# Two-layer graph attention on 8 cores: half of the probability tiles transposed on VectorE in 32x32 blocks and placed by transfers within SBUF

## The chip, the cores and the metric

One Trainium2 chip, all 8 of its cores. Each core runs the same program on its own two graphs of the sixteen and exchanges nothing with the others. The metric is the device time of the slowest core in microseconds; the median of the runs is quoted.

## What is computed

Two attention layers over graphs of 512 nodes with 384 features, 12 heads of 32. Cut to what matters:

```python
# layer 0: adj is added twice as bias, then output projection, residual, layer norm
q, k, v = x @ Wq.T, x @ Wk.T, x @ Wv.T + bv            # split into 12 heads of 32
scores = einsum('bqhd,bkhd->bhqk', q, k) * 384**-0.5 + (adj + adj)[:, None]
p = softmax(scores, axis=-1)                            # rows that are all zero count as masked
x = layernorm(x + einsum('bhqk,bkhd->bqhd', p, v) @ Wo.T + bo)
# layer 1: masked where adj <= 0, no output projection
scores = einsum('bhqd,bhkd->bhqk', q, k) / sqrt(32) + beta * adj[:, None]
scores = where(adj > 0, scores, -9e15)
x = layernorm(x + einsum('bhqk,bhkd->bhqd', softmax(scores), v))
```

Everything is float32. The score rows of a query lie on a partition with the 512 keys along the free side. The sum over keys needs the keys on the partitions, so each probability tile has to be transposed.

## The kernel before, in words

The program is written engine by engine, with semaphores by hand. A core works through four units in order: layer 0 graph 0, layer 0 graph 1, layer 1 graph 0, layer 1 graph 1. A unit has 48 slots, one for each tile of 128 queries by 512 keys of one head. Four slots, the four heads of a group on the same 128 queries, are a wave; eight slots, two waves, are a block (256 queries of four heads), so a unit has 6 blocks.

What a tile goes through, and where it stands in the code of before:

- `score` (TensorE, L695): the four score products of a wave, each into its own bank of `ps_s`. It is issued one wave ahead of the slot at hand, and each product waits until the tile of the wave before has left the bank (`maxed`).
- `maxima` (VectorE, L883): adds the bias, negates, writes `minus_s` to SBUF and keeps the row's extreme.
- `exponentials` (ScalarE, L799): the exponential in place (`probs` is the same memory as `minus_s`; there are two waves of it) with the row sum.
- `turn` (TensorE, L703): four transposes of 128x128 against an identity into one of the four `ps_work` banks.
- `turned_copy`: from that bank to `probsT`, on ScalarE (L808), or on VectorE (L914) for the 55 slots that the table `ON_DVE` lists.
- `weigh_values` (TensorE, L719): for a whole block, 16 products of `probsT` with the values. It stands at slot 4 of the next block (`WEIGH_AT`), and ScalarE copies its result out at slot 6 (`o_copy`, L820, `O_COPY_AT`). `probsT` has room for two blocks.

Beside the tiles there are jobs: the projections for the next heads and the next unit, output projection, normalisation (`SCHEDULES`, L608 for the products, L637, L662, L666 for transposes). They stand at fixed slots. TensorE does them between the turns, VectorE and ScalarE finish them one slot later. GpSimd prepares bias tiles, splits weights and adds rows. The four banks of `ps_work` are dealt out ahead of time to turned tiles, jobs and weighed blocks by `seats`. SyncE's queue issues all DMAs in the order in which they are written in `sp`: the weights and inputs at the start, `adj` two chunks at a time (`load_adj`), raw weights at the change of layer and the results (`store`). Each engine runs its instructions strictly in the order written, so an instruction that waits holds back all behind it on its engine.

## Time and profile before

| what | us |
|---|---|
| median of 3 runs (350.36 to 352.64) | 352.25 |
| the profiled execution, its own time | 352.45 |
| span of its slowest core (core 1), first to last instruction | 350.7 |
| spans of the 8 cores | 345.8 to 350.7 |

The span is what the stretches and shares of the profile divide. The execution's own time lies 1.75 us above it. The mean granted TensorE clock of the cores lies between 0.968 and 0.988 of full speed, and the medians of the two dies are 348.1 and 348.7 us.

### The profile page before, as it was taken

What the parts mean: (1) busy time and instruction counts of PE and PEld (TensorE: products, weight loads), DVE (VectorE), ACT (ScalarE), POOL (GpSimd) and SP (SyncE); (2) the same over time, 40 slices, a digit from 0 to 9 for tenths busy, and PEclk for the clock granted to TensorE, in tenths of its full rate; (3) what the DMA queues carried; (4) which work ended last, traced back from release to release, by engine and by line L of the source; (5) the groups of instructions that cost most, each with busy time, mean ns of one, the idle gap of its engine ahead of it and who ended that gap; (6) DMA issues with size and microseconds to landing.
All of it is one profiled execution on the core that took longest, in us unless ns stands there. A gap on an engine that the chain in (4) does not pass through costs nothing.

```text
span 350.7 us, 6952 instructions; the slowest of 8 cores (345.8 to 350.7 us)
## 1 busy us (share of the span) xinstructions
PE 320.6 (91%) x2424; PEld 217.4 (62%) x2424; DVE 214.9 (61%) x596; ACT 248.6 (71%) x604; POOL 107.3 (31%) x84
## 2 busy tenths in 40 slices
PE   1789999999998999969999899999999999999980
PEld 0438776667675758537786575854776656656550
DVE  2242546837447458797345856597345977676775
ACT  4246679986977894766786768588667797887760
POOL 0480059511213765184015224011302532100021
PEclk9999999999999999998999999999999999999996
DMA  6970007001020012010010200000001000010002
GB/s 176 225 207 28 3 1 240 3 0 62 3 68 0 8 62 69 2 62 2 0 62 0 64 0 2 0 2 1 2 1 62 2 0 3 1 63 28 2 3 90
DMA packets 10226, 14.08 MB, mean 40 GB/s; under 512 B 1488, under 2 KB 7376, under 8 KB 10192
## 3 DMA queue, kind: packets, MB, share of 16 engines
q1 hardware_dynamic: 10192, 13.64, 12.8%
q8 instruction: 20, 0.33, 0.4%
q14 instruction: 14, 0.11, 0.1%
HBM read 12.06 MB, written 1.57 MB: 39 GB/s over the span
## 4 chain that ended last, share of the span: by engine, by line
PE 78%; DVE 7%; issue 5%; ACT 3%; DMA 3%; POOL 2%; SPq 1%; POOLq 0%; DVEq 0%; ACTq 0%
PE ps_work L608 26%; PE ps_work L703 22%; PE ps_s L695 17%; PE ps_work L719 11%; DMA probsT<-in_L_gnn_Wv_dram 3%; DVE minus_s L883 2%; ACT minus_s L799 1%; DVE x_rows L967 1%; DVE probsT L914 1%; ACT probsT L808 1%; POOL v_sb L541 1%; PE ps_work L666 1%; POOL x_rows L518 1%; POOL scratch L530 1%; DVE live_row L901 0%
## 5 line engine op out<-in xcount | busy, mean ns | idle before, releaser
L883 DVE CUSTOM_DVE_ANT_0 minus_s<-ps_s,bias 128x512 f32<-128x512 f32 x192 | 125.5, 684 | 65.1 <-PE ps_s L695 48.4
L799 ACT ACTIVATE minus_s<-minus_s,minus_max 128x512 f32<-128x512 f32 x192 | 137.8, 720 | 12.1 <-DVE minus_max L883 11.9
L703 PEld LDWEIGHTS ps_work<-ident,minus_s 128*128 128x128 f32 x768 | 87.0, 142 | 53.0 <-issue 35.9
L808 ACT ACTIVATE probsT<-ps_work 128x512 f32<-128x512 f32 x137 | 81.7, 597 | 50.4 <-PE ps_work L703 50.0
L703 PE MATMUL ps_work<-ident,minus_s 128*128 128x128 f32 x768 | 110.5, 281 | 2.9 <-DVE probsT L914 1.3
L695 PE MATMUL ps_s<-k_sb,q_sb 32*128 32x512 f32 x384 | 75.6, 667 | 3.0 <-DVE minus_max L883 2.0
L914 DVE COPY probsT<-ps_work 128x512 f32<-128x512 f32 x55 | 37.8, 688 | 47.9 <-PE ps_work L703 47.9
L719 PE MATMUL ps_work<-probsT,v_sb 128*32 128x256 f32 x768 | 46.4, 382 | 0.8 <-issue 0.8
L695 PEld LDWEIGHTS ps_s<-k_sb,q_sb 32*128 32x128 f32 x384 | 23.9, 190 | 24.9 <-DVE minus_max L883 14.6
L799 ACT ACTIVATION_READ_ACCUMULATOR minus_s<-minus_s,minus_max 128x1 f32 x192 | 37.7, 196 | 0.0
L719 PEld LDWEIGHTS ps_work<-probsT,v_sb 128*32 128x32 f32 x768 | 22.7, 109 | 17.1 <-issue 4.7
L499 POOL TENSOR_SCALAR bias<-raw 128x512 f32<-128x512 f32 x8 | 15.4, 1923 | 54.9 <-DMA raw<-in_adj_dram 34.7
L541 POOL TENSOR_TENSOR v_sb<-scratch,bv_row 128x512 f32<-128x512 f32 x12 | 15.4, 1301 | 51.7 <-ACT scratch L774 28.9
L608 PE MATMUL ps_work<-xT_hi,w_hi 128*128 128x512 f32 x69 | 22.3, 432 | 1.8 <-ACT q_sb L785 1.7
L608 PE MATMUL ps_work<-xT_lo,w_hi 128*128 128x512 f32 x69 | 23.2, 419 | 0.0
L608 PE MATMUL ps_work<-xT_hi,w_lo 128*128 128x512 f32 x69 | 20.4, 405 | 0.0
L518 POOL TENSOR_TENSOR x_rows<-scratch,x_rows 128x384 f32<-128x384 f32 x6 | 6.0, 1003 | 43.9 <-DVE scratch L937 43.8
L497 POOL TENSOR_TENSOR bias<-raw 128x512 f32<-128x512 f32 x8 | 8.2, 1039 | 35.0 <-DVE minus_max L883 24.8
L883 DVE DVE_READ_ACCUMULATOR2_ANT minus_max<- 128x1 f32 x192 | 15.8, 82 | 0.0
L608 PE MATMUL ps_work<-w_lo,xT_hi 128*128 128x384 f32 x48 | 15.4, 376 | 0.0
L608 PEld LDWEIGHTS ps_work<-xT_hi,w_lo 128*128 128x128 f32 x69 | 13.4, 195 | 2.8
L608 PEld LDWEIGHTS ps_work<-xT_lo,w_hi 128*128 128x128 f32 x69 | 13.4, 195 | 2.7
(81 smaller groups left out, 292.2 us busy)
## 6 DMA issues: line engine op xcount, KB each, us to landing
raw<-in_adj_dram SPq DMA_DIRECT2D x8, 512.0 KB, 3.6
x_rows<-in_x_dram SPq DMA_DIRECT2D x2, 768.0 KB, 10.0
out_dram<-x_rows SPq DMA_DIRECT2D x8, 192.0 KB, 1.9
probsT<-in_x_turned_dram SPq DMA_DIRECT2D x3, 256.0 KB, 5.6
scratch<-in_x_turned_dram SPq DMA_DIRECT2D x1, 768.0 KB, 4.6
probsT<-in_L_gnn_Wv_dram SPq DMA_DIRECT2D x1, 576.0 KB, 9.5
x_rows<-in_L_gnn_Wo_dram SPq DMA_DIRECT2D x1, 576.0 KB, 8.0
raw<-in_L_gnn_Wv_dram SPq DMA_DIRECT2D x1, 576.0 KB, 4.6
```

Of the source, the lines that this page charges most:

```text
L497: pool.tensor_tensor(to, raw_rows, raw_rows, ALU.add).then_inc(bias_out.sem, 1)
L499: pool.tensor_scalar(to, raw_rows, 0.0, MASKED, ALU.is_le, ALU.mult).then_inc(bias_masked.sem, 1)
L518: pool.tensor_tensor(rows[:, c, :], out_rows[:, c, :], rows[:, c, :], ALU.add)\
L541: pool.tensor_tensor(v_sb[:, g], v_new[:, :, cols], bv_row[:, unit.layer, None, cols].to_broadcast([P, C, P]), ALU.add).then_inc(v_placed. ...
L608: mm = pe.matmul(ps, s(t), m(t), start=(k == 0), stop=(k == len(terms) - 1))
L695: pe.matmul(ps_s[:, h, :], q_sb[rows, g, P * c:P * c + P], k_sb[rows, g, :], start=True, stop=True, tile_position=(HD * h, 0)).then_inc(sc ...
L703: mm = pe.transpose(to[:, P * kc:P * kc + P], probs[:, t // GH % HELD, t % GH, P * kc:P * kc + P], ident[:])
L719: mm = pe.matmul(to[HD * h:HD * h + HD, HALF * half:HALF * half + HALF], v_sb[:, g, kc, HD * h:HD * h + HD], probsT[:, b % 2, h, kc, :], s ...
L799: act.activation(probs[:, t // GH % HELD, h, :], minus_s[:, t // GH % HELD, h, :], ACT.Exp, bias=minus_max[:, b % RING, c, h:h + 1], scale ...
L808: act.activation(probsT[:, b % 2, h, :, P * c:P * c + P], seat("t", unit, t).rearrange("p (c q) -> p c q", c=C), ACT.Copy).then_inc(turned ...
L883: dve.tensor_tensor_reduce(minus_s[:, t // GH % HELD, h, :], ps_s[:, h, :], bias[:, 2 * half + c, :], -1.0, BIG, ALU.add, ALU.min, minus_m ...
L914: dve.tensor_copy(probsT[:, b % 2, h, :, P * c:P * c + P], seat("t", unit, t).rearrange("p (c q) -> p c q", c=C)).then_inc(turned_out_dve. ...
```

## The change

Of each wave the first two tiles (`SWAPPED = 2`) are no longer turned by TensorE. VectorE transposes them within squares of 32 (`swap`, one instruction for a tile of 128x512) from `probs` to the new tile `swapped`. That puts every element on a right row inside its 32 partitions, and the squares are then brought to the partitions where they belong by 16 DMAs for each block, each moving 32 partitions by 2 KB from `swapped` to `probsT` (`move_block`, on SyncE's queue). The last block of the last unit is left as it was, so 92 of the 192 tiles go the new way, in 23 blocks with 368 DMAs. ScalarE copies all of the 100 tiles that TensorE still turns; `ON_DVE` is gone. `probsT` is laid out anew, so that what one DMA writes is contiguous: it is now written by ScalarE and read by TensorE in runs of 32 elements. `HEADS` permutes the heads of even waves to that end. The weighing moves from slot 4 to slot 5 and the copy of its result from 6 to 7. The plan of jobs is the same.

```diff
+HEADS = ((2, 3, 0, 1), (0, 1, 2, 3))
+SWAPPED = 2
+def swapped_on_dve(unit, t):
+    return t % GH < SWAPPED and not (is_last(unit) and t // (2 * GH) == BLOCKS - 1)
-WEIGH_AT = (4, 4, 4, 4)
-O_COPY_AT = 6
+WEIGH_AT = (5, 5, 5, 5)
+O_COPY_AT = 7
-        probsT = sb("probsT", [2, GH, C, HALF])
+        probsT = sb("probsT", [2, C, 2, GH, C, HD])
+        swapped = sb("swapped", [2, C, 2 * SWAPPED, C, HD])
...
+            def move_block(unit, b):
+                if is_last(unit) and b == BLOCKS - 1:
+                    return
+                sp.wait_ge(swap_out.sem, swap_out.at(unit, swaps_until(unit, 2 * GH * (b + 1))))
+                if o_ready.begun(unit, b - 1):
+                    sp.wait_ge(o_ready.sem, o_ready.at(unit, b - 1))
+                to = probsT[:, b % 2].rearrange("p a e h c q -> p a (e h c q)")
+                for a in range(C):
+                    for kq in range(C):
+                        sp.dma_start(to[HD * kq:HD * kq + HD, a, SWAPPED * P:3 * SWAPPED * P],
+                                     swapped[HD * a:HD * a + HD, b % 2, kq].rearrange("p h c q -> p (h c q)"))\
+                            .then_inc(moved[b % 2].sem, DMA)
...
 weigh_values (TensorE)
-                    for t in {copied_by_dve(unit, t): t for t in range(end - 2 * GH, end)}.values():
-                        pe.wait_ge(*turned_out(unit, t))
+                    pe.wait_ge(turned_out.sem, turned_out.at(unit, turns_until(unit, end)))
+                    if not (is_last(unit) and b == BLOCKS - 1):
+                        pe.wait_ge(moved[b % 2].sem, moved[b % 2].at(unit, C * C * DMA * (b // 2 + 1)))
...
-                                   v_sb[:, g, kc, HD * h:HD * h + HD], probsT[:, b % 2, h, kc, :],
+                                   v_sb[:, g, kc, HD * h:HD * h + HD],
+                                   probsT[:, b % 2, :, :, h, kc, :].rearrange("p a e q -> p e a q"),
...
 unit (TensorE)
-                    turn(own, slot)
+                    if not swapped_on_dve(own, slot):
+                        turn(own, slot)
...
-            def turned_copy(unit, t):
-                dve.tensor_copy(probsT[:, b % 2, h, :, P * c:P * c + P],
-                                seat("t", unit, t).rearrange("p (c q) -> p c q", c=C)).then_inc(turned_out_dve.sem, 1)
+            def swap(unit, t):
+                b, _, _, c, _ = place(t)
+                if t % (2 * GH) == 0 and moved[b % 2].begun(unit, C * C * DMA * (b // 2)):
+                    dve.wait_ge(moved[b % 2].sem, moved[b % 2].at(unit, C * C * DMA * (b // 2)))
+                dve.wait_ge(expd.sem, expd.at(unit, t + 1))
+                dve.transpose(swapped[:, b % 2, :, SWAPPED * c + t % GH].rearrange("p k c q -> p c k q"),
+                              probs[:, t // GH % HELD, t % GH, :].rearrange("p (c k q) -> p c k q", c=C, k=C))\
+                    .then_inc(swap_out.sem, 1)
...
 unit (VectorE)
+                    if slot % GH == 0:
+                        for t in range(slot, slot + GH):
+                            if swapped_on_dve(own, t):
+                                swap(own, t)
                     scoring = coming(slot, own, nxt)
                     if scoring is not None:
                         maxima(*scoring)
-                    if copied_by_dve(own, slot):
-                        turned_copy(own, slot)
```

What stands in a row now, at three places. TensorE in the last unit, between two weighings, where no job falls; first before (L703 turns, L695 scores, L719 weighs), then with the change (L723 turns, L715 scores, L740 weighs):

```order
L703 MATMUL ps_work<-ident,minus_s 128x128 x12
L695 MATMUL ps_s<-k_sb,q_sb 128x512 x4
L703 MATMUL ps_work<-ident,minus_s 128x128 x16
L695 MATMUL ps_s<-k_sb,q_sb 128x512 x4
L703 MATMUL ps_work<-ident,minus_s 128x128 x4
L719 MATMUL ps_work<-probsT,v_sb 32x256 x16
```

```order
L723 MATMUL ps_work<-ident,minus_s 128x128 x8
L715 MATMUL ps_s<-k_sb,q_sb 128x512 x4
L723 MATMUL ps_work<-ident,minus_s 128x128 x8
L715 MATMUL ps_s<-k_sb,q_sb 128x512 x4
L740 MATMUL ps_work<-probsT,v_sb 32x256 x16
```

32 transposes between two weighings become 16, and the weighing now comes straight behind a wave's scores.

VectorE at the same place of the last unit (ISA is the maxima instruction and its short read-out; L914 a copy of a turned tile, L897 and L920 the inverse of the sums); before, then with the change:

```order
L883 ISA minus_s,minus_max<-ps_s,bias 128x512 [waits scored]
L883 ISA minus_max 128x1
L914 COPY probsT<-ps_work 128x4x128 [waits turned,o_ready]
L883 ISA minus_s,minus_max<-ps_s,bias 128x512 [waits scored]
L883 ISA minus_max 128x1
L914 COPY probsT<-ps_work 128x4x128 [waits turned,o_ready]
```

```order
L920 RECIPROCAL rinv<-sums 128x2x4 [waits expd]
L937 STREAM_TRANSPOSE swapped<-minus_s 128x4x4x32 [waits expd] x2
L906 ISA minus_s,minus_max<-ps_s,bias 128x512 [waits scored]
L906 ISA minus_max 128x1
L906 ISA minus_s,minus_max<-ps_s,bias 128x512 [waits scored]
L906 ISA minus_max 128x1
```

The copies that stood between maxima and waited for TensorE's turns are gone; ahead of each wave's four maxima stand two transposes that wait for ScalarE's exponentials.

SyncE's queue in the last unit, with the change (L410 the moves, L398 the stores of the graph before):

```order
L410 DMA probsT<-swapped 32x512 [waits o_ready,swap_out]
L410 DMA probsT<-swapped 32x512 x15
L398 DMA out_dram<-x_rows 128x384 [waits normed] x4
L410 DMA probsT<-swapped 32x512 [waits o_ready,swap_out]
L410 DMA probsT<-swapped 32x512 x15
```

Where the queue of before held 28 rows in all, 23 groups of 16 short DMAs now stand between them, one group for each block.

## Rows read from the trace of the kernel before

**Rows 1.** The page: busy time and share by engine, then granted clock by slice.

```profile
PE 320.6 (91%) x2424; PEld 217.4 (62%) x2424; DVE 214.9 (61%) x596; ACT 248.6 (71%) x604; POOL 107.3 (31%) x84
PEclk9999999999999999998999999999999999999996
```

**Rows 2.** The page: the chain that ended last, by line.

```profile
PE ps_work L608 26%; PE ps_work L703 22%; PE ps_s L695 17%; PE ps_work L719 11%; DMA probsT<-in_L_gnn_Wv_dram 3%; DVE minus_s L883 2%; ACT minus_s L799 1%; DVE x_rows L967 1%; DVE probsT L914 1%; ACT probsT L808 1%; POOL v_sb L541 1%; PE ps_work L666 1%; POOL x_rows L518 1%; POOL scratch L530 1%; DVE live_row L901 0%
```

**Rows 3.** The page: costliest groups; busy us, mean ns of one, idle before, releaser.

```profile
L808 ACT ACTIVATE probsT<-ps_work 128x512 f32<-128x512 f32 x137 | 81.7, 597 | 50.4 <-PE ps_work L703 50.0
L914 DVE COPY probsT<-ps_work 128x512 f32<-128x512 f32 x55 | 37.8, 688 | 47.9 <-PE ps_work L703 47.9
```

**Rows 4.** Stretches: start:end, length, busy (count) of PE, PEld, DVE, ACT, POOL, clock, DMA.

```profile
48.81:326.91 278.10, 269.10 (x2102) 182.23 (x2101) 181.16 (x509) 214.28 (x527) 89.30 (x59) 0.99 0.09 28
84.92:97.05 12.13, 12.13 (x99) 8.26 (x98) 7.02 (x23) 9.65 (x25) 2.08 (x2) 1.00 0.11 30
228.14:238.30 10.16, 9.69 (x85) 5.71 (x84) 9.40 (x31) 8.65 (x22) 1.03 (x1) 1.00 0.01 2
```

**Rows 5.** The same view, of VectorE's copies alone (line L914).

```profile
84.92:97.05 12.13, 2.07 (x3) 1.00 0.11 30
228.14:238.30 10.16, 1.37 (x2) 1.00 0.01 2
```

**Rows 6.** Timeline of PE over one block without jobs: start, us, instructions.

```profile
316.63 1.93 PE L719 MATMUL ps_work<-probsT,v_sb 128*32 128x256 f32 x32
318.50 1.53 PE L703 MATMUL ps_work<-ident,minus_s 128*128 128x128 f32 x12
319.95 2.22 PE L695 MATMUL ps_s<-k_sb,q_sb 32*128 32x512 f32 x8
322.10 1.97 PE L703 MATMUL ps_work<-ident,minus_s 128*128 128x128 f32 x16
324.00 2.39 PE L695 MATMUL ps_s<-k_sb,q_sb 32*128 32x512 f32 x8
326.32 0.66 PE L703 MATMUL ps_work<-ident,minus_s 128*128 128x128 f32 x4
...
330.23 1.14 PE L695 MATMUL ps_s<-k_sb,q_sb 32*128 32x512 f32 x8
331.30 3.15 PE L703 MATMUL ps_work<-ident,minus_s 128*128 128x128 f32 x20
```

**Rows 7.** Timeline of DVE in the same block.

```profile
319.70 0.69 DVE L914 COPY probsT<-ps_work 128x512 f32<-128x512 f32 x1 [2.47 <-PE ps_work L703]
320.31 0.68 DVE L883 CUSTOM_DVE_ANT_0 minus_s<-ps_s,bias 128x512 f32<-128x512 f32 x1
```

**Rows 8.** Timeline of ACT, a copy and two exponentials behind it.

```profile
313.43 0.59 ACT L808 ACTIVATE probsT<-ps_work 128x512 f32<-128x512 f32 x1
313.91 0.72 ACT L799 ACTIVATE minus_s<-minus_s,minus_max 128x512 f32<-128x512 f32 x1
...
314.61 0.71 ACT L799 ACTIVATE minus_s<-minus_s,minus_max 128x512 f32<-128x512 f32 x1
```

**Rows 9.** Timeline of SyncE's queue: start, us of issue.

```profile
1.73 1.43 SPq L435 DMA_DIRECT2D probsT<-in_x_turned_dram  x3
...
5.26 1.17 SPq L380 DMA_DIRECT2D oT<-in_L_gnn_Wk_dram  x1
```

**Rows 10.** The page: DMA issues, KB each, us to landing.

```profile
raw<-in_adj_dram SPq DMA_DIRECT2D x8, 512.0 KB, 3.6
out_dram<-x_rows SPq DMA_DIRECT2D x8, 192.0 KB, 1.9
```

**Rows 11.** Timeline of all engines where GpSimd and VectorE both work in SBUF.

```profile
152.07 2.65 POOL L474 TENSOR_TENSOR w_lo<-raw,w_hi 128x1152 fp32r<-128x1152 f32 x1
...
152.25 2.50 DVE L906 TENSOR_SCALAR live_row<-live_row 128x8 f32<-128x8 f32 x1
```

**Rows 12.** Line L906 of VectorE: ns min/median/max of one, first and last start.

```profile
L906 DVE TENSOR_SCALAR live_row<-live_row x12: 170/172/2501, 45.9 to 196.6; 128x8 f32<-128x8 f32 x12
```

More of the change, by code:

```diff
@@ L129, in place, with swaps_until, turns_until @@
 def place(t):
-    wave, h = t // GH, t % GH
-    block = wave // 2
-    return block, block // 2, block % 2, wave % 2, h
+    wave = t // GH
+    block, c = wave // 2, wave % 2
+    return block, block // 2, block % 2, c, HEADS[c][t % GH]
+def swapped_on_dve(unit, t):
+    return t % GH < SWAPPED and not (is_last(unit) and t // (2 * GH) == BLOCKS - 1)
+def swaps_until(unit, t):
+    return sum(swapped_on_dve(unit, n) for n in range(t))
+def turns_until(unit, t):
+    return t - swaps_until(unit, t)
 def two_layer_graph_attention(nc, x, x_turned, adj, wq0, wk0, wv0, bv0, wo0, bo0,
@@ L207, in two_layer_graph_attention @@
         expd = signal("expd", SLOTS_OF_UNIT)
-        turned = signal("turned", SLOTS_OF_UNIT)
-        turned_out_act, turned_out_dve = signal("turned_out_act"), signal("turned_out_dve")
+        turned = signal("turned", SLOTS_OF_UNIT // 2)
+        turned_out = signal("turned_out", SLOTS_OF_UNIT // 2)
+        swap_out = signal("swap_out", SLOTS_OF_UNIT // 2)
+        moved = [signal(f"moved{i}", G * C * C * DMA) for i in range(2)]
         o_ready, o_out = signal("o_ready", BLOCKS), signal("o_out", BLOCKS)
@@ L321, in unit @@
                     now = slots_before[0] + slot
-                    take("t", own, slot, now + FREED_AFTER["t"])
+                    if not swapped_on_dve(own, slot):
+                        take("t", own, slot, now + FREED_AFTER["t"])
                     weighed = weighed_at(slot, own, post)
@@ L340, in coming @@
             return None if unit is None else (unit, t)
-        def copied_by_dve(unit, slot):
-            return slot in ON_DVE[unit.layer, unit.graph]
-        def turned_out(unit, t):
-            place_in_order = UNITS.index((unit.layer, unit.graph))
-            if t < 0:
-                place_in_order, t = place_in_order - 1, t + SLOTS_OF_UNIT
-            if place_in_order < 0:
-                return None
-            on_dve = [slot in ON_DVE[u] for u in UNITS[:place_in_order + 1] for slot in range(SLOTS_OF_UNIT)]
-            on_dve = on_dve[:place_in_order * SLOTS_OF_UNIT + t + 1]
-            return (turned_out_dve.sem, sum(on_dve)) if on_dve[-1] else (turned_out_act.sem, on_dve.count(False))
         seat_of = seats()
@@ L690, in score @@
                     pe.wait_ge(job_out["k"].sem, job_out["k"].at(unit, g + 1))
-                for h in range(GH):
-                    t, rows = GH * wave + h, slice(HD * h, HD * h + HD)
+                for t in range(GH * wave, GH * wave + GH):
+                    h = place(t)[-1]
+                    rows = slice(HD * h, HD * h + HD)
                     if maxed.begun(unit, t - GH + 1):
                         pe.wait_ge(maxed.sem, maxed.at(unit, t - GH + 1))
-                    pe.matmul(ps_s[:, h, :], q_sb[rows, g, P * c:P * c + P], k_sb[rows, g, :], start=True,
+                    pe.matmul(ps_s[:, t % GH, :], q_sb[rows, g, P * c:P * c + P], k_sb[rows, g, :], start=True,
                               stop=True, tile_position=(HD * h, 0)).then_inc(scored.sem, 1)
@@ L729, in unit @@
                         score(scoring[0], scoring[1] // GH)
-                    turn(own, slot)
+                    if not swapped_on_dve(own, slot):
+                        turn(own, slot)
                     weighed = weighed_at(slot, own, post)
@@ L833, in unit @@
                             o_copy(post, BLOCKS - 1)
-                    if not copied_by_dve(own, slot):
+                    if not swapped_on_dve(own, slot):
                         turned_copy(own, slot)
```

44 lines of the change are left out of this document (22 added, 22 removed), and 4 rows, old and new, of the table ON_DVE.

## The prediction

> **What bounds the kernel now.** I read the page's busy shares first. PE is busy 91% of the 350.7 us span, ScalarE 71%, VectorE 61%, GpSimd 31%, and the granted clock is at full speed in nearly every slice [rows 1]. Then the chain of waits: four PE lines (jobs, turns, scores, weighing) hold 26 + 22 + 17 + 11 = 76% of it, VectorE and ScalarE some 10% together [rows 2]. The turns of L703 are therefore 22% of the path, about 77 us for 192 tiles. Then the groups: ScalarE's and VectorE's copies of turned tiles sat idle before their start for 50.0 and 47.9 us, released by L703 [rows 3], so those engines follow TensorE. The timeline of a block without jobs, from weighing at 316.63 to weighing at 326.91, shows how 10.28 us are made [rows 6]: weighing 1.87, three turned tiles 1.45, scores 2.15, four tiles 1.90, scores 2.32, one tile 0.59. Eight score rows that wait for nothing take 1.07 (330.23 to 331.30, same group) and about 0.3 more until the next turn, so some 1.8 us of the 10.28 are TensorE waiting within the scores for the maxima. VectorE's maxima are late there because a copy stands before them, and that copy had waited 2.47 us for a turn [rows 7]. TensorE is thus the bound, with a small loop through VectorE inside it.
>
> **The change, part by part.**
>
> *Turns removed.* Twelve transposes take 1.45 us from start to start and sixteen 1.90 [rows 6], which is 0.48 us a tile. 92 tiles by 0.48 is 44.2 us. Where they lie: from the first weighing (48.81) to the weighing at 326.91 are 21 blocks with 84 of these tiles, 40.3 us [rows 4]. Seven lie in the first 48.81 us, where TensorE has other gaps; I take half of their 3.4 us. One lies in the end.
>
> *Copies.* VectorE loses 55 copies, and ScalarE has 100 instead of 137. Start to start, a copy takes ScalarE 0.48 us and an exponential with its read-out 0.70 [rows 8]. ScalarE's floor for a block is 8 x 0.70 + 4 x 0.48 + 0.3 = 7.8 us before jobs, under TensorE's.
>
> *Transposes on VectorE.* No row shows one. Nearest is the 128x512 copy from PSUM, 0.69 us long and 0.61 from start to start [rows 7]. Upper bound: two passes, 1.38 us. Lower: half of it, 0.34, as it reads SBUF and not PSUM. I take 0.69, the row with the same element count. VectorE then does 92 x 0.69 = 63 us in place of 37.8, 26 more. The Trainium skill, page "VectorE: DVE Perf Modes", section "The three transpose paths", has the engine transposing squares of 32 only, and gives 311 ns for 128x128 of bf16. Four of those would be an estimate of 1.24 us for 128x512, between my value and my upper end. No run here shows it yet.
>
> *Where VectorE becomes the bound.* I go through the 21 stretches from weighing to weighing and take for each the largest of three: PE busy less 1.92, ScalarE busy less 0.6 for each copy above four, VectorE busy less 0.69 for each of its copies plus 4 x 0.69. The stretch at 84.92 gives 12.13 - 1.92 = 10.2 for TensorE and 7.02 - 2.07 + 2.76 = 7.7 for VectorE [rows 4, 5]: it shortens fully. The one at 228.14, with layer norm and no job, gives 9.40 - 1.37 + 2.76 = 10.8 for VectorE against its 10.16 now: it shortens by nothing. TensorE is the largest in 15 of the 21, VectorE in 5, ScalarE in 1. Their sum is 240.7 us against 278.1. That is 37.4 saved as a ceiling. With 1.38 for a transpose the same sum is 269.9, a saving of 8.2.
>
> *The DMAs.* SyncE issues one in 0.48 us when they follow each other freely (three in 1.43) and in 1.17 when the queues are full [rows 9]. Landing of a 192 KB transfer takes 1.9 us [rows 10]; for 64 KB I take the same, bounded by 0.5 below and by the 3.6 of 512 KB above. A block's sixteen take 16 x 0.48 + 1.9 = 9.6 us from its last transpose. The weighing that waits for them stands behind four maxima, two transposes, four maxima (10 x 0.61 = 6.1) and a wave's scores (1.1), so 7.2 us later at the fastest, and roughly one block's length later in general, which after the change is 11.5 us on average (240.7 / 21). In stretches with jobs the DMAs are hidden; in the four or so without any they are late by up to 2.4 us. Behind the waiting weighing stand TensorE's turns, for them ScalarE's copies, and VectorE's transposes two waves later. Since `probsT` and `swapped` hold two blocks, a late move delays every second block's start, and I expect some 8.7 us for such a block instead of 10.28. On SyncE's queue the moves stand between loads that wait for the bias and for GpSimd's splits. Those waits end before the moves behind them are due, as the moves were put between them slot by slot.
>
> *Small parts.* Weighing reads `probsT` and ScalarE writes it in runs of 32 elements. No row shows such an access. Below is nothing, above I take a tenth of the weighing's 11% of the chain, 4 us, and I take 0. The weighing and its copy one slot later cost nothing where TensorE is full. In the last block VectorE no longer shares the copies: ScalarE copies three to four more tiles there, about 1.5 us at the end, which cancels the half of the start.
>
> *Sum.* Of the ceiling of 37.4 I take three quarters. For: with its copies gone VectorE no longer waits for turns, and the 1.8 us of waiting in a block's scores shrink. Against: three engines now lie within 20% of each other in most stretches (TensorE 11, ScalarE 9, VectorE 9.5 us a block), in strict order on each, and jobs stand where the old balance wanted them. 0.75 x 37.4 = 28. Span 350.7 - 28 = 322.7; the execution's own time is 1.75 above its span and within 0.2 of the median, so 324.
>
> **The rivals.**
>
> *Transfers that don't overlap (slower).* The point is the issue or service time of one 64 KB transfer. A mean stretch is 13.24 us now (278.1 / 21), so from 13.24 / 16 = 0.83 us each SyncE's queue, not an engine, sets the block. At 0.9 us a block takes 14.4, 21 of them 302 us, 24 more than now: 377 us. For: issues of 1.04 to 1.17 us stand in the trace [rows 9]. Against: they stand where whole weights from HBM filled the queues; three in a row went at 0.48. The Trainium skill, page "DMA: Bandwidth & Descriptors", section "Bandwidth", says that transfers under 64 KB are dominated by their descriptors and that DMAs want 1 MB. By its fixed 2 us each, if nothing overlapped, a block would take 32 us; the trace disagrees as to the overlap, since issues stand 0.48 apart while each is still under way.
>
> *VectorE held up by GpSimd.* A VectorE instruction of 128x8 elements took 2.50 us while GpSimd subtracted in SBUF [rows 11]; the median of its twelve is 0.17 [rows 12]. If the transposes behave so, 84 of them meet GpSimd busy in 89.3 of 278.1 us [rows 4]: 27 meetings at 0.6 us is 16 us on VectorE, and as VectorE is now close to the bound, all on the path: 340. Against: the maxima and copies of now run beside GpSimd without such rows. The Trainium skill, page "SBUF — State Buffer", section "Who interferes with whom", states that VectorE and GpSimd lock each other out when VectorE is in a mode with two ports; the trace agrees for that one row.
>
> *Transposes at double price.* By the sum with 1.38 us: 8.2 saved, 344.
>
> *Time given back.* TensorE's saved time returns as waits in the scores, because maxima now stand behind two transposes that wait for exponentials: then ScalarE and VectorE form a ring of one wave. Two transposes and a maximum take 1.83 us after the second exponential; ScalarE needs 2 x (0.48 + 0.70) = 2.36 for its two copies and exponentials in that time, so the ring has 0.5 us to spare. It would have to be wrong by a microsecond a wave: 350.
>
> **How the numbers follow.** Forecast 0.62 (own range 312 to 336), held by GpSimd 0.09, double price 0.06, given back 0.08, transfers 0.15. 1% of 352.25 is 3.5 us, about what a measurement of this kernel can tell from no change. Faster by more: 0.62 + 0.09 + 0.06 less 0.02 for tails = 0.75. Within: 0.09. Slower: 0.16. The range leaves out some 0.05 below 311 and the larger part of the slow rival above 356.
>
> **What would show it.** Right: turns x400 with 56 to 60 us less copy wait on ScalarE; PE busy near 280 us; transposes of 0.6 to 0.75 us x92; blocks without jobs near 9 us, those with VectorE's norm work unchanged; issues of `probsT<-swapped` 0.4 to 0.5 us apart. Wrong: a wait of TensorE in front of the weighing for the moves of over 3 us in most blocks (transfers), transposes above 1.1 us (price) or spread up to 2 us (GpSimd), or scores still waiting 2 us for maxima in every block (given back). A granted clock below 0.9 in the middle of the span would mean that TensorE's gaps have grown past what I allow.

## The result, and the profile after

The changed kernel took 362.85 us, the median of four runs (357.6 to 367.63), beside 351.71 for the kernel before on the same chip. In two of the four runs the cores of one or both dies showed a lower clock than in the others, and the comparison leaves these two out: ratio 1.020, interval 1.012 to 1.029. The change is slower, by about 7 us; that it is more than 2% slower does not follow. I had forecast 324.0. The profiled run took 357.6 us and its span is 355.7; the two runs that count average 358.7, and the experiments are compared with that.

The page of the kernel after, its busy shares, clock, chain and costliest groups (L906 maxima, L822 exponentials, L831 ScalarE's copies, L715 scores, L740 weighing, L723 turns, L937 VectorE's transposes):

```profile
PE 295.0 (83%) x2056; PEld 187.3 (53%) x2056; DVE 233.3 (66%) x633; ACT 229.6 (65%) x567; POOL 108.1 (30%) x84
...
PEclk9858996999999967969999999969999969879756
...
PE 44%; SPq 20%; issue 9%; DVE 8%; POOL 6%; DMA 6%; ACT 5%; POOLq 0%; DVEq 0%; ACTq 0%
...
L831 ACT ACTIVATE probsT<-ps_work 128x512 f32<-128x512 f32 x100 | 59.2, 593 | 41.0 <-PE ps_work L723 40.9
L715 PE MATMUL ps_s<-k_sb,q_sb 32*128 32x512 f32 x384 | 76.9, 683 | 2.2 <-DVE minus_max L906 1.3
L740 PE MATMUL ps_work<-probsT,v_sb 128*32 128x256 f32 x768 | 56.5, 444 | 16.1 <-DMA probsT<-swapped 9.3
L723 PE MATMUL ps_work<-ident,minus_s 128*128 128x128 f32 x400 | 60.2, 283 | 6.9 <-ACT minus_s L822 6.6
...
L937 DVE STREAM_TRANSPOSE swapped<-minus_s 128x512 f32<-128x512 f32 x92 | 59.6, 683 | 2.2 <-ACT minus_s L822 1.3
...
probsT<-swapped SPq DMA_DIRECT2D x368, 64.0 KB, 2.0
```

Against [rows 1] PE is busy 83% of the span and not 91%, and VectorE's share rose from 61% to 66%. Against [rows 2] the chain has a new member: SyncE's queue holds 20% of it, and PE 44%. So TensorE did get the time that was taken from it, and lost it to something that runs beside it. The weighing group says where: 16.1 us idle ahead of it, 9.3 of them in four waits for the moves and 5.2 in one wait that the profile puts down to nothing, and 444 ns for a product where the kernel before has 382.

The cause is seen best where a block ends. SyncE's queue (start, us) and TensorE at the two weighings that wait longest, both of the last unit, and the last weighing:

```profile
299.55 19.96 SPq L410 DMA_DIRECT2D probsT<-swapped  x31
...
321.71 10.48 SPq L410 DMA_DIRECT2D probsT<-swapped  x16
```

```profile
311.33 3.64 PE L740 MATMUL ps_work<-probsT,v_sb 128*32 128x256 f32 x32 [3.10 <-DMA probsT<-swapped]
...
321.20 1.93 PE L740 MATMUL ps_work<-probsT,v_sb 128*32 128x256 f32 x32
...
333.90 3.64 PE L740 MATMUL ps_work<-probsT,v_sb 128*32 128x256 f32 x32 [4.17 <-DMA probsT<-swapped]
...
342.81 3.64 PE L740 MATMUL ps_work<-probsT,v_sb 128*32 128x256 f32 x32 [0.75 <-ACT probsT L831]
```

Sixteen issues take 10.48 us, 0.655 each (0.61 to 0.67 in other rows of sixteen), and the last lands about 2 us after its issue. From 299.55 to 332.19 the queue has work almost without a pause: 31 moves, four stores in 2.06 us, 16 moves. From the last transpose (about 321.4) the block is ready at 333.9, 12.5 us later, where I had 9.6. And the waits have a second price: 32 products that take 1.93 us in most blocks take 3.64 behind both waits, and on this core at the last weighing too. The windows of the same stretches, from weighing to weighing and to the end (core 1; the last three columns are granted clock, DMA share, GB/s):

```profile
321.20:333.90 12.70, 7.38 (x74) 4.68 (x74) 5.25 (x18) 11.10 (x30) 0.00 (x0) 0.95 0.46 131
333.90:342.80 8.90, 7.05 (x46) 4.29 (x46) 1.75 (x4) 1.47 (x3) 1.55 (x2) 0.50 0.00 0
342.80:355.70 12.90, 4.49 (x38) 2.02 (x38) 6.14 (x18) 0.38 (x1) 1.96 (x3) 0.63 0.17 61
```

The second place is the switch of layers. SyncE's queue, then GpSimd and TensorE (POOL L491 and L493 split the raw weight, L522 splits the turned output, L627 is the output projection that needs it):

```profile
99.91 17.48 SPq L410 DMA_DIRECT2D probsT<-swapped  x24
117.44 0.57 SPq L379 DMA_DIRECT2D raw<-in_L_gnn_Wv_dram  x1
118.55 9.95 SPq L410 DMA_DIRECT2D probsT<-swapped  x16
```

```profile
123.33 2.11 POOL L491 TENSOR_TENSOR w_hi<-raw,factor_col 128x1152 fp32r<-128x1152 f32 x1 [10.48 <-DMA raw<-in_L_gnn_Wv_dram]
125.52 2.61 POOL L493 TENSOR_TENSOR w_lo<-raw,w_hi 128x1152 fp32r<-128x1152 f32 x1
128.08 3.72 POOL L522 TENSOR_TENSOR xT_lo<-oT,xT_hi 128x512 fp32r<-128x512 f32 x3
...
131.94 1.30 PE L627 MATMUL ps_work<-wo_hi,xT_hi 128*128 128x384 f32 x3 [7.57 <-POOL xT_lo L522]
```

The load of a raw weight stands behind a row of 24 moves on SyncE's queue; the last sixteen of them are block 0's, which could as well stand behind it (e2). GpSimd sits 10.48 us for it, its next work in order is late, and TensorE waits 7.57 us for that. The stretch from weighing to weighing here is 23.4 us (119.8 to 143.2) where the kernel before has 15.6 (124.7 to 140.3).

### The profile page after: what moved, and what is told of

The parts are those of the page before. It is cut to its first block, busy times and chain, and to the rows that moved or that the text cites. A ratio compares the mean times of both kernels' runs of the same rounds, so it can differ in the third digit from the quotient of the medians.

```text
span 355.7 us, 6450 instructions; the slowest of 8 cores (349.0 to 355.7 us)
## 1 busy us (share of the span) xinstructions
PE 295.0 (83%) x2056; PEld 187.3 (53%) x2056; DVE 233.3 (66%) x633; ACT 229.6 (65%) x567; POOL 108.1 (30%) x84
## 4 chain that ended last, share of the span: by engine, by line
PE 44%; SPq 20%; issue 9%; DVE 8%; POOL 6%; DMA 6%; ACT 5%; POOLq 0%; DVEq 0%; ACTq 0%
PE ps_work L627 20%; SPq L410 19%; PE ps_s L715 9%; PE ps_work L740 8%; PE ps_work L723 5%; DVE minus_s L906 4%; DMA probsT<-in_L_gnn_Wv_dram 2%; ACT minus_s L822 2%; POOL xT_lo L522 2%; DVE swapped L937 2%; DMA probsT<-swapped 2%; DMA raw<-in_L_gnn_Wv_dram 2%; PE ps_work L656 2%; POOL v_sb L560 1%; ACT probsT L831 1%
## 5 line engine op out<-in xcount | busy, mean ns | idle before, releaser
L906 DVE CUSTOM_DVE_ANT_0 minus_s<-ps_s,bias 128x512 f32<-128x512 f32 x192 | 123.3, 682 | 69.0 <-PE ps_s L715 48.5
L822 ACT ACTIVATE minus_s<-minus_s,minus_max 128x512 f32<-128x512 f32 x192 | 137.7, 720 | 42.8 <-DVE minus_max L906 42.7
L831 ACT ACTIVATE probsT<-ps_work 128x512 f32<-128x512 f32 x100 | 59.2, 593 | 41.0 <-PE ps_work L723 40.9
L715 PE MATMUL ps_s<-k_sb,q_sb 32*128 32x512 f32 x384 | 76.9, 683 | 2.2 <-DVE minus_max L906 1.3
L740 PE MATMUL ps_work<-probsT,v_sb 128*32 128x256 f32 x768 | 56.5, 444 | 16.1 <-DMA probsT<-swapped 9.3
L723 PE MATMUL ps_work<-ident,minus_s 128*128 128x128 f32 x400 | 60.2, 283 | 6.9 <-ACT minus_s L822 6.6
L723 PEld LDWEIGHTS ps_work<-ident,minus_s 128*128 128x128 f32 x400 | 47.1, 144 | 27.1 <-issue 15.1
L937 DVE STREAM_TRANSPOSE swapped<-minus_s 128x512 f32<-128x512 f32 x92 | 59.6, 683 | 2.2 <-ACT minus_s L822 1.3
L740 PEld LDWEIGHTS ps_work<-probsT,v_sb 128*32 128x32 f32 x768 | 26.7, 125 | 48.3 <-issue 34.9
L822 ACT ACTIVATION_READ_ACCUMULATOR minus_s<-minus_s,minus_max 128x1 f32 x192 | 37.4, 195 | 0.0
L715 PEld LDWEIGHTS ps_s<-k_sb,q_sb 32*128 32x128 f32 x384 | 24.1, 193 | 23.6 <-DVE minus_max L906 12.9
L627 PE MATMUL ps_work<-xT_hi,w_hi 128*128 128x512 f32 x69 | 22.1, 430 | 1.8 <-ACT q_sb L808 1.8
L627 PE MATMUL ps_work<-xT_lo,w_hi 128*128 128x512 f32 x69 | 22.2, 411 | 0.0
L627 PE MATMUL ps_work<-xT_hi,w_lo 128*128 128x512 f32 x69 | 20.4, 405 | 0.0
L627 PEld LDWEIGHTS ps_work<-xT_hi,w_hi 128*128 128x128 f32 x69 | 11.9, 195 | 9.8 <-issue 4.6
L906 DVE DVE_READ_ACCUMULATOR2_ANT minus_max<- 128x1 f32 x192 | 15.8, 82 | 0.0
L627 PEld LDWEIGHTS ps_work<-xT_lo,w_hi 128*128 128x128 f32 x69 | 13.1, 189 | 4.3 <-issue 1.5
L627 PEld LDWEIGHTS ps_work<-xT_hi,w_lo 128*128 128x128 f32 x69 | 13.4, 194 | 3.0
## 6 DMA issues: line engine op xcount, KB each, us to landing
x_rows<-in_x_dram SPq DMA_DIRECT2D x2, 768.0 KB, 10.5
```

The costliest lines, as they stand in the source:

```text
L627: mm = pe.matmul(ps, s(t), m(t), start=(k == 0), stop=(k == len(terms) - 1))
L715: pe.matmul(ps_s[:, t % GH, :], q_sb[rows, g, P * c:P * c + P], k_sb[rows, g, :], start=True, stop=True, tile_position=(HD * h, 0)).then_i ...
L723: mm = pe.transpose(to[:, P * kc:P * kc + P], probs[:, t // GH % HELD, t % GH, P * kc:P * kc + P], ident[:])
L740: mm = pe.matmul(to[HD * h:HD * h + HD, HALF * half:HALF * half + HALF], v_sb[:, g, kc, HD * h:HD * h + HD], probsT[:, b % 2, :, :, h, kc, ...
L822: act.activation(probs[:, t // GH % HELD, t % GH, :], minus_s[:, t // GH % HELD, t % GH, :], ACT.Exp, bias=minus_max[:, b % RING, c, h:h + ...
L831: act.activation(probsT[:, b % 2, :, c, h], seat("t", unit, t).rearrange("p (c a q) -> p a c q", c=C, a=C), ACT.Copy).then_inc(turned_out. ...
```

## The experiments

Three theories were set against each other. Q: SyncE's queue, sixteen issues a block at 0.655 us, late for the weighing and in the way of other loads. R: a ring of maxima, transposes and exponentials holds TensorE's scores, whatever the moves do. L: the probabilities' new layout, written and read in runs of 32 elements, slows ScalarE or TensorE. Each kernel's time is beside the kernel before on the same chip (351.3 to 352).

| label | what | us, median | ratio to before | interval |
|---|---|---|---|---|
| the change | | 362.85 (358.7) | 1.020 | 1.012 to 1.029 |
| e1_one_move | one move of 1 MB a block | 331.8 | 0.943 | 0.939 to 0.947 |
| e2_weights_first | raw weight ahead of the moves | 353.4 | 1.003 | 1.000 to 1.006 |
| e3_layout_alone | before, with the new layout | 352.1 | 1.001 | 1.000 to 1.003 |
| e4_first_wave | transposes all in a block's first wave | 380.6 | 1.083 | 1.079 to 1.087 |
| e5_filler | TensorE kept busy in two waits | 356.3 | 1.010 | 1.007 to 1.013 |
| e6_weights_last | e2, and the end's moves taken away | 344.9 | 0.981 | 0.978 to 0.983 |
| e7_act_share | four moves of sixteen from ScalarE | 352.2 | 1.001 | 0.998 to 1.004 |
| e8_later_fixed | e6, weighing half a block later | 362.3 | 1.027 | 1.021 to 1.032 |
| e9_act_share_wl | e6 and e7 | 350.6 | 0.997 | 0.994 to 1.000 |
| e10_one_move_wl | e6 with one move | 332.7 | 0.948 | 0.943 to 0.952 |
| e11_later_one_move | e8 with one move | 360.3 | 1.024 | 1.021 to 1.026 |
| e12_eight_moves_wl | e6 with eight moves | 336.0 | 0.956 | none |

**e1_one_move.** The same bytes in one transfer; it doesn't bring the squares to their partitions.

```diff
-                for a in range(C):
-                    for kq in range(C):
-                        sp.dma_start(to[HD * kq:HD * kq + HD, a, ...], swapped[HD * a:HD * a + HD, b % 2, kq]...)
+                sp.dma_start(to[:, :, SWAPPED * P:3 * SWAPPED * P], swapped[:, b % 2]...)
```

> Leaves out the placing: each block's 1 MB goes from swapped to probsT in one DMA of 128 partitions, so the squares of 32 stay on the wrong partitions; bytes, transposes, turns and waits are those of the changed kernel, only the 16 issues become 1. Theory Q (SyncE's issues: 16 x 0.65 us and 2.0 us landing come after the last transpose, and the raw weights wait behind them): the weighing no longer waits, 322 to 332 us. Theory R (the ring of maxima, transposes and exponentials, in strict order, gives the saved turns back): no change from the changed kernel, 352 to 360 us. Theory L (runs of 32 elements in probsT are slow to write and read): no change either, 352 to 360 us.

331.8 us, 27 less than the change. Everything else is as in the changed kernel: transposes, copies, layout, order. So moving by sixteen issues and not by one costs some 27 us, and R is not what makes this kernel slow. (Count, or size and partitions of a transfer: e12 below.)

**e2_weights_first.** The load of the raw weight goes back ahead of block 0's moves, as it stood before.

```diff
+                if switching:
+                    sp.wait_ge(bias_out.sem, bias_out.at(own, C))
+                    load_raw_weight(6)
                 move_block(own, 0)
```

> The changed kernel with one edit on SyncE's queue: in the unit where the layer changes, the load of the first raw weight stands ahead of block 0's moves instead of behind them. Theory Q says that about 8 us of the loss is made there (from weighing 119.8 to weighing 143.2 the changed kernel takes 23.4 us, against 15.6 before): 348 to 353 us against some 358.7. Theories R and L: within 2 us of the changed kernel.

353.4 us, 5.3 less than 358.7. One load, issued behind one block's moves instead of ahead of them, cost that, with an uncertainty of some 2 us, as only two runs of the change count.

**e3_layout_alone.** The kernel before, with `probsT` in the layout of the change and nothing else.

```diff
-        probsT = sb("probsT", [2, GH, C, HALF])
+        probsT = sb("probsT", [2, C, 2, GH, C, HD])
```

> The kernel before with the new layout of probsT alone: ScalarE and VectorE write it and TensorE reads it in runs of 32 elements; no tile goes another way. Theory L: 356 to 360 us, with weighing products over 0.40 us or copies over 0.62 us. Theories Q and R: within 1 us of before, 350 to 353 us, copies 0.60 us, 32 weighing products in 1.93 us.

352.1, ratio 1.001 (interval 0.9998 to 1.0025). The layout costs nothing that can be measured. L has fallen.

**e4_first_wave.** VectorE transposes all four tiles of a block's first wave, one ahead of each maximum, so that the moves start half a block sooner (`HEADS` goes back to 0, 1, 2, 3 in both waves).

```diff
-    return t % GH < SWAPPED and not (is_last(unit) and t // (2 * GH) == BLOCKS - 1)
+    return t % (2 * GH) < 2 * SWAPPED and not (is_last(unit) and t // (2 * GH) == BLOCKS - 1)
...
-                    if slot % GH == 0:
-                        for t in range(slot, slot + GH):
-                            if swapped_on_dve(own, t):
-                                swap(own, t)
+                    if swapped_on_dve(own, slot):
+                        swap(own, slot)
```

> The changed kernel with the same number of transposed tiles and of DMAs, but all four tiles of a block's first wave instead of two of each wave, one transpose ahead of each maximum: the moves can be issued half a block earlier, some 5 us. Theory Q: the weighing waits little, the raw weights stay late: 338 to 350 us. Theory R: the same transposes stand in the same ring, within 3 us of the changed kernel's 358.7 or above it. Theory L: no change.

380.6 us: the time went up by 22 where Q had it fall. The waits of this kernel (engine, what waited for what: us in total, times, longest):

```profile
DVE minus_s L906 <- PE ps_s L715: 80.3, 25, 7.1
...
ACT probsT L831 <- PE ps_work L723: 55.8, 41, 2.6
...
PEld ps_s L715 <- DVE minus_max L906: 47.4, 52, 1.8
```

The weighing waits for no move, but TensorE and VectorE wait for each other: the weight loads of TensorE's scores 47.4 us for maxima (12.9 in the change, 14.6 before), VectorE 80.3 for scores. By the order of the work, one wave has a transpose ahead of each maximum, and the next has none and waits for scores that stand behind TensorE's turns. R's ring shows in this order, not in the change's, whose transposes are shared between the waves two and two. This one order of VectorE does not buy the moves' cost back; others were not run.

**e5_filler.** In two waits of the last unit TensorE turns the identity 24 times into a bank that the weighing overwrites.

```diff
+                    for n in range(FILL if is_last(unit) and b in (2, 4) else 0):
+                        pe.transpose(seat("o", unit, b)[:, P * (n % C):P * (n % C) + P], ident[:], ident[:])
                     if not (is_last(unit) and b == BLOCKS - 1):
                         pe.wait_ge(moved[b % 2].sem, ...)
```

> Question: what does TensorE's granted clock cost after a wait for the moves? In the last unit alone, ahead of the waits for the moves of blocks 2 and 4 (idle 3.10 and 4.17 us in the changed kernel, and each 32 weighing products took 3.64 us behind them instead of 1.93), 24 transposes of the identity (some 0.15 us each, 3.6 us) go into the bank that weighing overwrites. They add work and remove none. If the idle time is what brings the clock to its lower level: both weighings take 1.9 to 2.2 us, the clock in the last 13 us rises from 0.63 to 0.8 or more, and the time falls by 3 to 6 us against the changed kernel (353 to 356). If the clock falls for another reason (a throttle that runs its own course), weighings stay at 3.6 us and the time is 358 to 362, as the filling costs what it fills. Theory R has no opinion: 358.

The last two weighings of its slowest core (L744 here), and the windows from there to the end:

```profile
339.00 1.93 PE L744 MATMUL ps_work<-probsT,v_sb 128*32 128x256 f32 x32 [1.21 <-DMA probsT<-swapped]
...
344.66 1.93 PE L744 MATMUL ps_work<-probsT,v_sb 128*32 128x256 f32 x32 [0.75 <-ACT probsT L835]
```

```profile
339.00:344.66 5.66, 3.80 (x46) 2.43 (x46) 1.13 (x3) 1.47 (x3) 0.83 (x1) 1.00 0.01 3
344.66:355.80 11.14, 2.78 (x38) 1.57 (x38) 6.67 (x18) 0.39 (x1) 2.69 (x4) 0.79 0.19 71
```

The same 84 matrix instructions and the same tail take 16.8 us where they took 21.8 on the change's slowest core: the first window has the clock at 1.00 and not 0.50. It holds for all cores. The weighing behind the longer wait takes 3.64 us on each of the eight in the change and 1.93 on each with the filler, and from that weighing to the end are 18.8 to 22.1 us (20.3 in the mean) against 16.8 on seven cores and 18.5 on one. So the idle wait itself brings the clock to its lower level, and what follows a wait of 4 to 5 us costs 2 to 5 more, 3.3 in the mean. In the median 2.4 us are left of it (356.3 against 358.7), less than the 3 to 6 that I expected. The first filling gains nothing: its 24 turns take 4.50 us on the slowest core, where those of the second take 2.81, longer than the wait that they fill, and on six of eight cores the weighing behind them comes 13.4 us after the one before it, where the change has 11.9 to 12.6. The Trainium skill, page "TensorE: Matmul & The Clock Gate", section "HAM oscillation — how this bites in real kernels", tells of a kernel in which waits for DMAs between groups of products bring the clock down and the next group starts slow; the trace agrees, in the 3.64 us behind the waits of 3.1 and 4.2 us.

**e6_weights_last.** e2, and block 4 of the last unit is turned on TensorE as block 5 is, so that no moves stand at the end. That is four tiles more for TensorE (16 products of L723, 416 and not 400); the eight in the text below counts the whole block.

```diff
-    return t % GH < SWAPPED and not (is_last(unit) and t // (2 * GH) == BLOCKS - 1)
+    return t % GH < SWAPPED and not (is_last(unit) and t // (2 * GH) >= BLOCKS - 2)
```

> The raw weight's load goes ahead of block 0's moves, as before, and block 4 of the last unit is turned on TensorE as its block 5 is (8 turns more there, no moves). Theory Q: the first part gives 5.7 us (measured by itself); the second takes away the 4.17 us wait at the end with its halved clock and adds 8 turns of 0.48 us, 3.8: the last two stretches (333.9 to 355.7 = 21.8 us) become some 17 to 18, so another 2 to 4 us: 350 to 353 in all, about the kernel before. Theory R: the end was bound by the alternation of maxima and exponentials, the second part gives nothing or costs up to 4: 353 to 358.

344.9 us: below both ranges of that text, and some 2% faster than the kernel before (interval 0.978 to 0.983). The last two weighings now start at 325.82 and 331.48 and take 1.93 each; the longest wait for moves that is left is at 305.70:

```profile
305.70 3.64 PE L740 MATMUL ps_work<-probsT,v_sb 128*32 128x256 f32 x32 [3.21 <-DMA probsT<-swapped]
...
325.82 1.93 PE L740 MATMUL ps_work<-probsT,v_sb 128*32 128x256 f32 x32
...
331.48 1.93 PE L740 MATMUL ps_work<-probsT,v_sb 128*32 128x256 f32 x32 [0.75 <-ACT probsT L831]
```

From 325.82 to the end are 16.8 us, as with the filler, and four tiles more cost less than the wait did. This second half of the edit is worth 353.4 - 344.9 = 8.5 us by difference.

One place of the same kind stays in e6. The load of the next raw weight is issued at 128.11, behind a row of moves; with one move a block (e10) it goes out at 115.19. GpSimd waits for it, the norm stands behind GpSimd's splits, and TensorE waits for the normalised rows:

```profile
132.59 2.11 POOL L489 TENSOR_TENSOR raw<-raw,factor_col 128x1152 f32<-128x1152 f32 x1 [10.27 <-DMA raw<-in_L_gnn_Wq_dram]
...
145.44 1.09 PE L656 MATMUL ps_work<-ident,x_rows 128*128 128x128 f32 x4 [7.04 <-DVE x_rows L991]
```

The stretch around it takes 18.49 us (130.94 to 149.43) and 13.83 in e10; of these 4.7 us e10 loses 2.2 again in the next stretch (15.98 against 13.74).

**e7_act_share and e9_act_share_wl.** Of the sixteen moves SyncE issues twelve and ScalarE four. ScalarE's stand in the middle of the block, right behind its last transposes and not half a block after them: below, the transposes end at 297.93 and ScalarE's first issue is at 299.24.

```diff
+                for a in range(C - ACT_MOVES, C):
+                    for kq in range(C):
+                        act.dma_start(...).then_inc(moved[b % 2].sem, DMA)
```

> Of a block's sixteen moves SyncE issues twelve and ScalarE four, half a block after the last transpose, when nothing holds them. Everything else as in the changed kernel. Theory Q: SyncE's chain from the last transpose to the last landing is 12 x 0.655 + 2.0 = 9.9 us instead of 12.5. The waits of weighing for the moves (16.1 us in the whole and the halved clock behind them) shrink; ScalarE pays 4 x 0.1 to 0.6 us a block, 23 blocks: 9 to 55 us of its time, of which it has some 3 us a block to spare. If an issue costs ScalarE 0.1 us the time is 348 to 353; if it costs 0.6, 355 to 365. In either case weighing's idle time on moves is under half of the changed kernel's. Theory R: 358 to 365, and weighing's wait is replaced by scores' waits for maxima.

352.2 us, in the cheap case of that text although an issue costs ScalarE 0.6 us, and the weighing waits 0.6 us in all for moves instead of 9.3. That is what Q says. But ScalarE pays, and TensorE's turns wait 13.5 us for its exponentials instead of 6.6. Its queue and its instructions in one block of e7:

```profile
299.24 0.51 ACTq L845 DMA_DIRECT2D probsT<-swapped  x1
299.53 0.74 ACT L824 ACTIVATE minus_s<-minus_s,minus_max 128x512 f32<-128x512 f32 x1
299.79 1.10 ACTq L845 DMA_DIRECT2D probsT<-swapped  x1
...
300.91 1.26 ACTq L845 DMA_DIRECT2D probsT<-swapped  x2
302.22 0.72 ACT L824 ACTIVATE minus_s<-minus_s,minus_max 128x512 f32<-128x512 f32 x1 [1.85 <-issue]
```

The first issue runs beside an exponential. Behind the exponential at 299.53 ScalarE is idle for 1.85 us, until its issues are done.

> Both repairs together: the raw weight ahead of block 0's moves and block 4 of the last unit turned on TensorE (344.9 by themselves), and four of a block's sixteen moves issued from ScalarE's queue (6.5 us by itself, 352.2 against 358.7). Theory Q: the effects add where they lie in different blocks; the end is already cured, which was a part of the second one's gain (its wait of 4 us and the clock behind it), so 340 to 343. If ScalarE's own issues are by now what costs (its idle time before the exponentials grew), 344 to 349.

350.6 us: with the two repairs the sharing makes it slower by 5.7 us than e6, outside both cases that I had written. In its chain ScalarE and its queue hold 17 + 9%, and TensorE's turns wait 12.8 us for exponentials where they wait 5.4 in e6. Here, moving issues to an engine that works moved their cost onto its path.

**e8_later_fixed and e11_later_one_move.** The weighing of a block goes from slot 5 of the next block to slot 1 of the one after, what depends on it follows, with both repairs.

```diff
-WEIGH_AT = (5, 5, 5, 5)
-O_COPY_AT = 7
+WEIGH_AT = 1
+O_COPY_AT = 2
```

> A block is weighed four slots (half a block) later: in slot 1 of the block after next instead of slot 5 of the next one, with its copy in slot 2, and what stands behind it in order (jobs r and n of the unit before) two slots or so later; the last unit's block 4 is turned on TensorE and weighed in slot 45, and the raw weight goes ahead of block 0's moves. The same work and the same sixteen moves. Theory Q: the moves have some 6 us more, 12.5 us are covered, weighing waits nowhere over 1 us; clock 0.95 or more; what is left is the price that the single large move showed (331.8), plus up to 5 for jobs that come late: 331 to 340, faster than the kernel before. SyncE's queue as such holds a block at 16 x 0.655 = 10.5 us, under the mean of 13. Theory R (the ring of maxima, transposes and exponentials costs the time): the moves were never what mattered, 350 to 358.

362.3 us, where I had 331 to 340. The weighing waits for no move there (0.7 us, for a copy), yet the time is 17 us above e6.

> The kernel with the later weighing (362.3, slower than forecast), its sixteen moves replaced by the single large one (squares not placed). If the late weighing itself costs the time (its place among the scores, and the jobs, norm and next-unit values that it delays): 352 to 360, however cheap the moves are. If the moves still cost there, in a way that the waits don't show (SyncE's queue behind them, contention): 332 to 345.

360.3: with a single cheap move the late weighing is as slow. It is the place that costs, not the moves. By the trace of e8 TensorE's weight loads for the scores wait 27.8 us for maxima (13.4 in e6), and at the layer switch the norm is late for projections that now stand behind the weighing. Which of these holds how much I did not separate. The waits for maxima fit R in this order too, but no run shows that they are the cause; giving the moves a longer window in this way is no repair.

**e10_one_move_wl.** Both repairs and the single move.

> The large single move of before (one transfer of 1 MB a block, the squares not brought to their partitions) with both repairs. It is the measure of what all the issues still cost once the two repairs are made. Theory Q: with a single issue neither repair finds much to cure (a raw weight is behind one issue, not sixteen; the end's block was covered), 329 to 332, and the difference to 344.9, some 14 us, is what sixteen issues a block cost in the other blocks. If the repairs helped for a reason that has nothing to do with the moves, it falls by 14 us as the sixteen-issue kernel did, to 318.

332.7, as e1 (331.8). The repairs cure only what sixteen issues cause: they gain 13.8 us with sixteen moves and nothing with one. TensorE's weighing waits for no move in e10. Three windows of e6 and then of e10, from a weighing to the same weighing in both; the middle one is all jobs:

```profile
43.92:163.17 119.25, 101.66 (x763) 65.71 (x763) 83.45 (x235) 82.83 (x207) 52.40 (x33) 0.94 0.47 124
163.17:226.21 63.04, 57.73 (x441) 37.90 (x440) 50.58 (x138) 47.06 (x118) 18.18 (x14) 0.96 0.39 100
226.21:331.48 105.27, 95.18 (x689) 56.63 (x688) 66.98 (x185) 76.81 (x191) 17.76 (x13) 0.90 0.32 82
```

```profile
45.34:158.44 113.10, 104.18 (x763) 66.03 (x762) 87.28 (x236) 82.73 (x207) 54.68 (x34) 0.94 0.40 136
158.44:221.48 63.04, 57.72 (x440) 37.89 (x440) 49.66 (x138) 47.13 (x118) 15.99 (x12) 0.96 0.28 94
221.48:318.90 97.42, 90.65 (x689) 54.56 (x688) 66.97 (x185) 76.81 (x191) 17.77 (x13) 0.94 0.24 86
```

63.04 us in both: where the blocks are long, sixteen moves cost no more than one. The loss, 6.15 and 7.85 us, lies in the stretches with short blocks and at the layer switch, and the clock is lower in the last one.

**e12_eight_moves_wl.** e6 with eight transfers of 128 KB over 64 partitions (squares not placed).

> Both repairs, and a block's 1 MB moved in eight transfers of 128 KB over 64 partitions instead of sixteen of 64 KB over 32 (the squares are not brought to their partitions in this one). Is it the count of issues or the bytes that holds the moves? If each issue costs SyncE its 0.655 us whatever it carries: 8 x 0.655 + 2.0 = 7.2 us from last transpose to last landing, covered in every block, so near the single move, 333 to 336. If an issue's time goes with its bytes or partitions (1.3 us each): 12.5 us as with sixteen, 343 to 346.

336.0 us (335.1 to 336.1 in three of its four runs). The issues of e6 and of this kernel (x, then ns min/median/max) take the same time each:

```profile
L410 SPq DMA_DIRECT2D probsT<-swapped x352: 507/591/1798, 28.5 to 313.6; - x176
```

```profile
L410 SPq DMA_DIRECT2D probsT<-swapped x176: 461/583/2202, 29.0 to 301.6; - x176
```

The bytes of a block are the same in e6, e12 and e10, so it is the count of transfers. Sixteen to eight gives 8.9 us, eight to one 3.4.

## Why the prediction was wrong, step by step

- *Turns removed, copies.* Right. 400 turns are left, 60.2 us of PE busy, and ScalarE has its 100 copies.
- *Transposes.* Right: 683 ns, where I took 0.69, for the nearest row with the same element count [rows 7]. That it came so near is in part luck, as that row reads PSUM and my bounds were 0.34 and 1.38. The estimate of 1.24 us that I had worked out from the Trainium skill, page "VectorE: DVE Perf Modes", section "The three transpose paths", does not hold: a transpose of 128x512 took 0.68.
- *The DMAs.* This is the step that failed, in three ways. The issue: I took 0.48 from three loads in a row [rows 9]; it is 0.655 in sixteen that follow each other, so a block is ready 12.5 us after its last transpose and not 9.6. The same queue of the kernel before had five small loads in a row, from 6.48 us on, at 0.56 to 0.84 each, 0.68 in the mean, which I did not use. The queue: "Those waits end before the moves behind them are due" looked at whether the loads hold up the moves, and not at whether the moves hold up the loads. One raw weight behind them cost 5.3 us (e2). The cover: I counted about four blocks late by up to 2.4 us, and took nothing off for them by themselves. Four waits there are, 0.4, 1.7, 3.1 and 4.2 us, 9.3 in all, but the longest lies near the end, where only the last block follows (8.5 us, e6). Against one move a block the sixteen issues cost 27 us (e1), or 26 by e10, three times what the waits for them add up to: 5.3 by the raw weight, 8.5 at the end, and 12.2 in what the two repairs leave (344.9 - 332.7).
- *What stands behind a wait.* I priced a wait at its length. TensorE's clock falls to 0.50 behind the longer ones, and 32 products take 3.64 us instead of 1.93. The filler shows it: 17.0 us instead of 20.3 in the mean of the cores. My own sign for it came: slices of the middle with a clock under 0.9.
- *Three quarters of the ceiling.* Too high. With the moves cheap, 351.7 - 332.7 = 19 us are saved, half of 37.4, so some 8 us of the miss of 34.7 are not the sixteen issues (7.8 by e1, 8.7 by e10, which turns four tiles more on TensorE). I had let the scores' waits for maxima shrink; they did not: their weight loads wait 13.3 us in e10 and 14.6 before. One place I can name is the stretch with the layer norm. I had it unchanged at 10.16 us [rows 4]; it takes 13.23 in e10, and 13.2 in the change and in e6 as well. Part of that is that the weighing stands a slot later, which lets a second turn of normalised rows into the stretch:

```profile
208.25:221.48 13.23, 10.88 (x76) 5.47 (x73) 11.39 (x35) 8.79 (x23) 1.03 (x1) 0.80 0.30 112
```

  VectorE does 11.39 us of work there (I had 10.8), and its transposes and norm stand ahead of maxima that TensorE's scores wait for; PE waits, and has the clock at 0.80. The mean clock of the cores is 0.941 to 0.953 in e10 and 0.968 to 0.988 before. PE busy is 295.0 in the change and 288.7 in e10, and not near 280. The clock's share shows in rows of equal work: the 768 weighing products take 52.8 us in e10 and 46.4 before, the 24 turns of normalised rows 5.7 and 3.8, 8.3 us together, with 3.64 us for 32 products also at weighings that wait for no move. How much of this lies on the path no run isolates.
- *Layout.* Taken at nothing, and e3 shows nothing that can be measured.
- *The rivals.* The slower one, transfers that don't overlap, had the right engine and the wrong point. I let SyncE's queue decide from 0.83 us an issue, where it would set the mean block. It decides at 0.655, since blocks are not of mean length: those without jobs take 10 us, and 16 x 0.655 = 10.5. Even a sum over the 21 stretches, as I made it for three engines, shows little with SyncE's queue as the fourth: at 10.5 us it is the largest in 6 of them and adds some 5 us to the 240.7, and at my 0.48 it adds nothing. The rest of the 27 lies outside such a sum, in order and in the clock, and no run splits it. VectorE held by GpSimd and the double price did not happen (92 transposes, 683 ns in the mean). Time given back in the ring did not happen in this order; the waits of e4 and e8 fit it in theirs. The Trainium skill, page "DMA: Bandwidth & Descriptors", section "Bandwidth", asks for transfers of 1 MB or more; the runs agree that larger is faster here (e6, e12 and e10: 344.9, 336.0 and 332.7 us with 64 KB, 128 KB and 1 MB), and what they vary is the number of issues on one queue at the same bytes.

A version that places all squares and beats both kernels is e6: all sixteen moves, one load put ahead of them and one block excepted, 344.9 us against 351.8.

## What to carry to other kernels

Treat the queue that issues transfers as an engine: give it a busy time in every stretch, count times the issue's duration in a full row of them, and look for what else stands behind it, in both directions. A mean block hides the short ones; price the last block by itself, as nothing covers it. A wait of TensorE of some microseconds can cost more than its length, when the clock falls behind it, and issues handed to a working engine can be paid on that engine's path.

## What the runs showed that I had not expected

- One transfer within SBUF costs SyncE 0.58 to 0.59 us in the median to issue and 0.61 to 0.67 in a row of sixteen. It is the same for 64 KB over 32 partitions and 128 KB over 64; the 1 MB transfer over 128 partitions took 0.60. The 1 MB landed after 4.9 us in the median in e1 and 5.4 in e10, 64 KB after 2.0.
- Issues from ScalarE's queue hold back its own work: 1.85 us idle between two exponentials with three issues there, though the issue before them ran beside an exponential (e7).
- Where the issues are covered, sixteen transfers a block cost TensorE, VectorE and ScalarE no more than one of the same bytes: 63.04 us in both e6 and e10.
